# Attention with a gated expert layer on eight cores: tasks placed in other slots, row statistics in three parts, the gate's sum as two

## The chip, the cores and the metric

One Trainium2 chip, all 8 of its cores. Every core runs the same program on its own order of the batches, and no core waits for another. The metric is the device time of the slowest core in microseconds (us), median of several runs.

## The reference

The input x holds 8 batches of 256 tokens of 128 features. It is normed by rows; then an attention with 16 heads of 8 features is iterated three times, and an expert layer picks in each of 8 groups one of 64 hidden units by the largest logit. The result is x + attention * silu(expert).

```python
x = L0_attn_x
xn = _layernorm(x, axis=-1)
s = _L0_attn_ref(xn, ...)                    # 3 rounds
g = _silu(_L0_ffn_ref(xn, ...))
x = x + s * g
...
# one round of the attention
qp = qcur @ lq_w.T + lq_b
sq = _ln(qp, lnc_w)
scores = jnp.einsum('bhqd,bhkd->bhqk', sq, sk) * inv_sqrt_e
probs = jax.nn.softmax(scores, axis=-1)
out = jnp.einsum('bhqk,bhkd->bhqd', probs, vp)
qcur_n = jnp.where(upd, qcur + iter_out, qcur)
...
# the expert layer
lr = xf @ m1
mask_logits = jnp.einsum('bl,lxy->bxy', lr, m2) + mb
quant_mask = jnp.argmax(mask_logits, axis=-1)
mid = jnp.einsum('ai,aji->aj', xf, w)        # w: the picked columns
res = jnp.einsum('ai,aij->aj', jax.nn.relu(mid), v) + b2
```

How the rounds end depends on the mean change of all batches. A core therefore runs seven of the eight batches in its first two rounds, and in the third the one that it writes.

## The kernel before, in words

The program `straight` is written engine by engine (`block.vector`, `block.scalar`, ...), each with its own loop over the same 56 **slots** (`for i in range(NG)`), tied by semaphores. A slot is one group of 4 heads for one batch and one round (a *step* of `STEPS`, 4 slots each, 2 in two of them).

In slot i TensorE issues in this order: the scores of group i (`scores`, 8 matmuls into 4 of the 6 banks of `sc`), the tasks that `EARLY[i]` names, the weighted sums of group i - 2 (`outputs`, 16 matmuls into one of the two banks of `pp`), the tasks that `LATE[i]` names. ScalarE takes the exponential of each group in two instructions into `e_sb`. The scores of group i + 1 need the first exponential of group i to be done, since they write its banks again, so TensorE is never much more than one group ahead.

A **task** is a small piece of work that runs beside the attention: TensorE writes a bank, VectorE reads it in `consume`. All tasks share the one bank of `pp` that the running step does not accumulate in (`bank_of`; the banks swap roles from step to step, `window`). So TensorE holds a task back until the reader of the task before it is done (`used`), holds the first task of a window back until the step's sums were copied out (`outputs_out`, `o_copied`), and holds the first `outputs` of a new step back until the last task of the window before was read.

The kinds of task: `p` projects 128 tokens (read in two instructions); `kq` turns the normed keys and queries of a batch (two), `q` those of a later round (two), both then stored and loaded again by DMA for the scores; `t` turns a step's result back to tokens (a reciprocal and a product). Of the expert layer and the end: `x` (normed rows turned), `lr`, `lg` (logits, two), `f`, `m`, `h`, `rh` and `rs` (the two halves of the second product), `a`, `s`, `y`. `rh` and `rs` stand in one window, accumulate in the same bank, and only `rs` is read, into `gate`. `f` turns the picks, `h` counts them.

The norms of keys and queries run in stages at slots counted back from their task (`LEADS`, `before`): GpSimd squares (`square`, `update`), VectorE sums (`variance`, `variance_of`), ScalarE guesses a root (`guess_of`, two short instructions behind the slot's exponentials), GpSimd refines it (`refine`, four steps, then `q_n`), VectorE scales the keys (`normed_keys`, stage `WEIGHED`). ScalarE's queue is in order, so a guess whose input is late holds up the next exponentials; VectorE's is in order too.

`row_stats(3)` makes the statistics of the last six tiles of rows: six `bn_stats`, six `bn_aggr` and the scaling L1936 on VectorE in slot 8, a guess (`guess_rows(3)`) on ScalarE in slot 9, three steps of `row_scales(3)` on VectorE in slot 10. `gated` turns `gate` into a silu on VectorE (a reciprocal of 256 columns) ahead of `s`.

```python
for i in range(NG):                    # TensorE
    scores(i)
    for task in EARLY.get(i, []):
        do(task)
    if i >= LAG:
        outputs(i - LAG)
    for task in LATE.get(i, []):
        do(task)
```

Of the kernel before, what the change touches and what calls it, by code (L numbers as in the profile page):

```python
# [132 lines left out]
EARLY = {2: [("p", 7)], 3: [("pick", 1)], 4: [("kq", 2)], 7: [("kq", 3)], 8: [("t", 0)], 12: [("t", 1)],  # L133
# [4 lines left out]
LATE = {5: [("pick", 2)], 6: [("b", 0)], 9: [("x", 0)], 10: [("p", 8)], 11: [("q", (1, 0))], 14: [("t", 2)],  # L138
# [1381 lines left out]
def straight(nc, flag, x, x_t, x_rows, layers, mixes, pick, cols, rows, m2, ident_bf, first_hit, out):  # L1520
    sems = []
    ctx = ExitStack()
    with ctx:
# [348 lines left out]
        def _(dve):  # L1872
# [312 lines left out]
            def consume(task):  # L2185
                kind, i = task
                if kind == "p":
                    later_tile(i)
                elif kind == "pick":
                    pick_out(i, 1)  # L2190
                elif kind == "kq":
                    set_out(i)
                elif kind == "q":
                    queries_out(i)
                elif kind == "t":
                    tokens(i)
# [87 lines left out]
        def _(pool):  # L2284
# [201 lines left out]
            for i in range(NG):  # L2486
# [24 lines left out]
        def _(act):  # L2511
# [123 lines left out]
        def _(pe):  # L2635
# [67 lines left out]
            def do(task):  # L2703
# [310 lines left out]
```

## Time and profile before

| | us |
|---|---|
| median of 3 runs | 160.12 (159.03 to 160.33) |
| the profiled execution: its time | 160.03 |
| its span, slowest core (core 1) | 157.8 |
| spans of the eight cores | 156.1 to 157.8 |
| TensorE busy, share of the span | 83% |
| ScalarE busy | 78% |
| VectorE busy | 58% |
| GpSimd busy | 48% |

The trace below is that of the profiled execution on its slowest core, in us from the first instruction. The rest of its time, 2.2 us, lies around the span. PE is TensorE's matmuls, PEld its weight loads, DVE VectorE, ACT ScalarE, POOL GpSimd, SPq the queue of SyncE. The engines are busy for much of the time but none all the time, so the profile is read by stretches: which engine sets the next slot, and for whom it waits.

### The profile page before, as it was taken

To read this page: it belongs to the slowest core of one execution; us is meant where nothing else is said; L and a number is where in the kernel's file an instruction comes from. 1 tells how busy PE (TensorE), PEld (TensorE's weight loads), DVE (VectorE), ACT (ScalarE), POOL (GpSimd) and SP (SyncE) were. 2 spreads that over 40 slices of the span, in tenths; PEclk is the share of its full clock that TensorE was granted. 3 is DMA by queue.
4 is the path that set the end of the run, shared out by engine and by line. 5 is a ranking of instruction groups with operands and counts; after the bars stand their busy time and mean duration, and the time that the engine had idled before them with its cause. 6 is when DMAs were issued, how large, how long until landed. Compare 5 with 4: busy or idle time off the path is not lost.

```text
span 157.8 us, 4238 instructions; the slowest of 8 cores (156.1 to 157.8 us)
## 1 busy us (share of the span) xinstructions
PE 131.7 (83%) x1622; PEld 62.1 (39%) x1622; DVE 91.0 (58%) x235; ACT 123.6 (78%) x175; POOL 75.0 (48%) x181
## 2 busy tenths in 40 slices
PE   7877889997967987999799796788998999879820
PEld 7851355345432333433333342343433353433310
DVE  6659866563795663653875556446464544573440
ACT  3245559999789799898988789968999988998500
POOL 3841658676655388445065167874532731101100
PEclk9999699999999999999999999999999999999995
DMA  5379512542632301344040450236422213023000
GB/s 142 95 191 288 180 27 54 161 131 89 178 110 66 113 24 50 88 139 127 20 118 2 137 133 0 71 98 194 115 69 71 66 37 100 0 71 100 4 0 19
DMA packets 22714, 14.49 MB, mean 92 GB/s; under 512 B 1693, under 2 KB 21725, under 8 KB 22686
## 3 DMA queue, kind: packets, MB, share of 16 engines
q1 hardware_dynamic: 22398, 13.87, 30.5%
q10 hardware_dynamic: 288, 0.28, 0.7%
q8 instruction: 14, 0.23, 0.7%
q14 instruction: 14, 0.11, 0.3%
HBM read 8.64 MB, written 5.51 MB: 90 GB/s over the span
## 4 chain that ended last, share of the span: by engine, by line
PE 52%; DVE 19%; ACT 9%; POOL 9%; issue 6%; DVEq 0%; POOLq 0%
PE f_pp L2637 33%; PE f_sc L2637 11%; ACT f_e_sb L2618 6%; PE f_pp L2733 5%; PE f_pp L2688 2%; DVE f_kq_parts L2044 2%; DVE f_kq_parts L2046 2%; PE f_pp L2727 2%; POOL f_q_n L1714 2%; DVE f_stat L1924 1%; POOL f_sq L2353 1%; DVE f_qk L1976 1%; DVE f_xt L2180 1%; POOL f_qk L2362 1%; DVE f_gm L2152 1%
## 5 line engine op out<-in xcount | busy, mean ns | idle before, releaser
L2618 ACT ACTIVATE f_e_sb<-f_sc 128x1024 f32<-128x1024 f32 x112 | 106.8, 1026 | 11.6 <-PE f_sc L2637 11.2
L2637 PE MATMUL f_pp<-f_e_sb,f_v_sb 128*32 128x256 f32 (+1 forms) x896 | 59.4, 383 | 2.9 <-issue 1.9
L2637 PEld LDWEIGHTS f_pp<-f_e_sb,f_v_sb 128*32 128x32 f32 (+1 forms) x896 | 22.3, 102 | 27.7 <-issue 13.1
L2637 PE MATMUL f_sc<-f_kq_res 32*128 32x256 f16 x448 | 22.3, 272 | 2.3 <-ACT f_e_sb L2618 2.0
L2637 PEld LDWEIGHTS f_sc<-f_kq_res 32*128 32x128 f16 x448 | 6.9, 92 | 21.9 <-issue 10.8
L2467 POOL TENSOR_TENSOR f_d_new<-f_o_new,f_kept 128x256 f32<-128x256 f32 x5 | 3.6, 727 | 22.6 <-DVE f_o_new L2088 22.6
L2733 PE MATMUL f_pp<-f_mix_s,f_o_t 128*128 128x128 f32 x56 | 9.4, 287 | 4.0 <-DVE f_kq_parts L2046 1.4
L2083 DVE RECIPROCAL f_rden<-f_pp 128x32 f32<-128x32 f32 (+1 forms) x15 | 5.2, 345 | 12.3 <-PE f_pp L2733 12.3
L2071 DVE COPY f_o_t<-f_pp 128x512 f32<-128x512 f32 (+1 forms) x15 | 9.7, 650 | 3.2 <-PE f_pp L2637 2.8
L2424 POOL TENSOR_TENSOR f_qk<-f_qk,f_kept 128x128 f32<-128x128 f32 (+1 forms) x16 | 6.7, 440 | 7.9 <-DVE f_kept L2098 7.6
L2637 PE MATMUL f_sc<-f_w_all,f_xt 128*128 128x512 f32 x12 | 7.8, 779 | 2.6 <-ACT f_v_sb L2551 1.7
L2733 PEld LDWEIGHTS f_pp<-f_mix_s,f_o_t 128*128 128x128 f32 x56 | 5.9, 141 | 9.5 <-DVE f_o_t L2071 2.8
L2637 PE MATMUL f_pp<-f_w_all,f_xt 128*128 128x512 f32 x16 | 9.0, 644 | 0.0
L1976 DVE SCALAR_TENSOR_TENSOR f_qk<-f_pp,f_y,f_bias 128x256 f32<-128x256 f32 x8 | 3.9, 484 | 7.3 <-PE f_pp L2637 7.3
L2353 POOL TENSOR_TENSOR f_sq<-f_qk 128x512 f32<-128x512 f32 x5 | 5.2, 1040 | 4.0 <-DVE f_v_sb L1990 3.9
L2044 DVE CAST f_kq_parts<-f_pp 128x512 f16<-128x512 f32 x6 | 4.2, 692 | 4.7 <-PE f_pp L2688 4.7
L2061 DVE CAST f_q_parts<-f_pp 128x256 f16<-128x256 f32 x8 | 3.4, 423 | 5.6 <-PE f_pp L2727 5.6
L2727 PE MATMUL f_pp<-f_mix_s,f_q_n 128*128 128x128 f32 x16 | 3.4, 295 | 3.0 <-POOL f_q_n L1714 2.2
L2362 POOL TENSOR_TENSOR f_qk<-f_qk,f_wkd 128x256 f32<-128x256 f32 x7 | 5.1, 729 | 1.5 <-DVE f_q_n L1714 1.1
L2403 POOL TENSOR_TENSOR f_qk<-f_qk,f_bias 128x256 f32<-128x256 f32 (+1 forms) x8 | 5.6, 695 | 0.0
L2637 PE MATMUL f_pp<-f_ones 128*128 128x128 f32 x20 | 4.6, 429 | 1.0 <-POOL f_ones L2286 1.0
L2429 POOL TENSOR_TENSOR f_squ<-f_qk 128x256 f32<-128x256 f32 x8 | 4.9, 614 | 0.6
(192 smaller groups left out, 193.8 us busy)
## 6 DMA issues: line engine op xcount, KB each, us to landing
f_kq_res<-f_q_scr SPq DMA_DIRECT2D x12, 256.0 KB, 2.9
f_q_scr<-f_q_parts SPq DMA_DIRECT2D x16, 128.0 KB, 2.2
f_q_scr<-f_kq_parts SPq DMA_DIRECT2D x12, 128.0 KB, 2.1
f_k_scr<-f_kq_parts SPq DMA_DIRECT2D x6, 256.0 KB, 2.4
f_kq_res<-f_k_scr SPq DMA_DIRECT2D x4, 256.0 KB, 3.7
f_row_s<-in_rows SPq DMA_DIRECT2D x1, 608.0 KB
f_xt<-in_x_t SPq DMA_DIRECT2D x1, 384.0 KB, 6.2
f_x_sb<-in_x_rows SPq DMA_DIRECT2D x1, 384.0 KB, 7.1
```

What stands on the lines that cost most here:

```text
L1976: return dve.scalar_tensor_tensor(qk[:, :, t, :], pj[:, 0:2 * D].rearrange("p (a d) -> p a d", a=2), y12[:, t:t + 1], bias[:, 0:2 * D].rea ...
L2044: dve.tensor_copy(high, bank).then_inc(kq_high, 1)
L2071: dve.tensor_copy(o_t[:, s % 2, some], pp[:, s % 2, some]).then_inc(o_copied, 1)
L2083: steps.done(dve.reciprocal(over, slots[:, :, :, VA - 1]))
L2353: pool.tensor_tensor(sq[:, b % 2], both, both, ALU.mult).then_inc(squared, 1)
L2362: steps.done(pool.tensor_tensor(keys, keys, wkd[:, :].unsqueeze(1).to_broadcast([P, QT * H, HD]), ALU.mult))
L2403: steps.done(pool.tensor_tensor(qc[:, tiles, some], qc[:, tiles, some], by.to_broadcast([P, QT, HALVES[b] * D // 2]), ALU.add))
L2424: last = pool.tensor_tensor(changed[:, :, :, x_], changed[:, :, :, x_], by[:, :, :, x_, :, HD:], ALU.add)
L2618: act.activation(e_sb[:, n % EUNITS, :].rearrange("p (a x) -> p a x", a=UNIT), sc[:, ring(UNIT * n):ring(UNIT * n) + UNIT, :], ACT.Exp, sc ...
L2637: return pe.matmul(out_, l, r, start=start, stop=stop)
L2727: last = pe.transpose(bank[:, q * P:(q + 1) * P], q_n[:, m % 2, q, :], id_s)
L2733: last = pe.transpose(bank[:, (2 * q + u) * P:(2 * q + u + 1) * P], o_t[:, i % 2, u * T + q * P:u * T + (q + 1) * P], id_s)
```

## The change

Four things change. The two tables place the tasks in other slots, and many that stood in `EARLY` now stand in `LATE`; `LEADS` follows for three of the `q`. VectorE's loop now does `normed_keys` between a slot's early and late tasks, where it did it behind both. `row_stats(3)` is taken apart: `bn_stats` of two, three and one tiles in slots 2, 3 and 4, the rest in slot 6, the guess in slot 6, the scaling in slot 7; the same three steps for the core's own rows move from slots 4, 6, 7 to 3, 4, 7. And `rh` is now read by itself into `gate`, so that `rs` starts a sum of its own, which VectorE adds to `gate`.

```diff
-EARLY = {2: [("p", 7)], 3: [("pick", 1)], 4: [("kq", 2)], 7: [("kq", 3)], 8: [("t", 0)], 12: [("t", 1)],
...
+EARLY = {2: [("p", 7)], 3: [("pick", 1)], 4: [("kq", 2)], 7: [("kq", 3)], 8: [("t", 0)], 9: [("p", 8)],
...
-OWN = [task for task in ORDER if task[0] in ("b", "x", "lr", "lg", "f", "m", "h", "rs", "a", "s", "y")]
+OWN = [task for task in ORDER if task[0] in ("b", "x", "lr", "lg", "f", "m", "h", "rh", "rs", "a", "s", "y")]
...
-         ("q", (1, 0)): (3, 2, 1, 1, 1), ("q", (1, 3)): (5, 4, 3, 3, 2), ("q", (1, 1)): (4, 3, 2, 2, 1)}
+         ("q", (1, 0)): (3, 2, 1, 1, 1), ("q", (1, 1)): (4, 3, 2, 2, 1),
+         ("q", (1, 5)): (4, 3, 2, 2, 1), ("q", (1, 6)): (4, 3, 2, 2, 1)}
...
                 if kind == "rs":
+                    last = dve.tensor_tensor(gate, bank[:, 0:T], gate, ALU.add)
+                if kind == "rh":
                     last = dve.tensor_scalar(gate, bank[:, 0:T], col["b2"], None, ALU.add)
...
-                if i == 10:
-                    row_scales(3)
-                for task in TASKS.get(i, []):
+                for task in EARLY.get(i, []):
+                    consume(task)
+                for b in sets(i, WEIGHED):
+                    normed_keys(b)
+                if i == 6:
+                    row_variances(3)
+                for task in LATE.get(i, []):
                     consume(task)
...
-                if i == 8:
-                    row_stats(3)
-                for b in sets(i, WEIGHED):
-                    normed_keys(b)
+                if i == 2:
+                    dve.wait_ge(x_in[3], 16)
+                    row_sums(range(8, 10))
+                if i == 3:
+                    row_sums(range(10, 13))
+                if i == 4:
+                    row_sums(range(13, SNT))
+                if i == 7:
+                    row_scales(3)
...
-                if i == 9:
+                if i == 6:
                     guess_rows(3)
...
-                if i == SLOT["x", 0] - 3:
+                if i == SLOT["x", 0] - 6:
                     act.wait_ge(own_scaled, 1)
...
                 if kind in ("rh", "rs"):
 
-                    pe.wait_ge(own_used, OWN_OF["h", 1] + 1)
-                    for f in range(0, FT // 2) if kind == "rh" else range(FT // 2, FT):
-                        last = mm(bank[:, 0:T], w2_s[:, f * D:(f + 1) * D], hh[:, f, :], start=f == 0, stop=f == FT - 1)
+                    first = 0 if kind == "rh" else FT // 2
+                    pe.wait_ge(own_used, OWN_OF["h", first // 2] + 1)
+                    for f in range(first, first + FT // 2):
+                        last = mm(bank[:, 0:T], w2_s[:, f * D:(f + 1) * D], hh[:, f, :], start=f == first,
+                                  stop=f == first + FT // 2 - 1)
```

Where the tasks stand now, slot by slot, early ones with an E (a `q` by round and batch):

| slots | before | now |
|---|---|---|
| 9 to 17 | x 9; p8 10; q10 11; t1 E12; p9 E13; t2 14; q11 E16; p10 E17 | p8 E9; x 10; q10 11; t1 E12; p9 E13; t2 14; p10 15; q11 16; lr 17 |
| 18 to 28 | kq4 18; lr 19; t3 E20; p11 E21; lg0 22; q12 23; t4 E24; p12 E25; lg1 26; kq5 27; t5 E28 | kq4 18; t3 19; p11 20; lg0 E21; t4 22; q12 23; p12 24; lg1 E25; kq5 26; t5 27; f E28 |
| 29 to 37 | p13 E29; t6 30; q20 E32; f E33; kq6 34; m0 35; t7 E36; q13 E37 | p13 E29; t6 30; q20 31; q13 32; kq6 34; m0 35; t7 36; h0 E37 |
| 38 to 46 | m1 38; t8 39; q14 E41; t9 42; h0 43; t10 44; h1 45; q15 E46; rh 46 | t8 38; q14 39; m1 40; h1 E41; t9 42; q15 E43; t10 44; rh 45; a 46 |
| 47 to 53 | rs E47; a 48; t11 49; q16 E50; s E51; t12 52; y 53 | rs E47; t11 48; q16 49; s 50; t12 52; y 53 |

TensorE around the first of the two `lg` (slots 20 to 22). The rows are instructions in their order: `f_sc<-f_kq_res` is a slot's scores, `f_e_sb,f_v_sb` its outputs, `f_w_all` a `p`, `f_m_s,f_lr_t` the `lg`, `f_o_t` a `t`. Before:

```order
L2733 MATMUL f_pp<-f_mix_s,f_o_t 128x128 x4
L2637 MATMUL f_pp<-f_e_sb,f_v_sb 32x256 x8
L2637 MATMUL f_sc<-f_kq_res 128x256 x8
L2637 MATMUL f_pp<-f_w_all,f_xt 128x512
L2637 MATMUL f_pp<-f_e_sb,f_v_sb 16x256 x8
L2637 MATMUL f_sc<-f_kq_res 128x256 x8
L2637 MATMUL f_pp<-f_e_sb,f_v_sb 32x256 x8
L2637 MATMUL f_pp<-f_m_s,f_lr_t 128x512
```

and now:

```order
L2743 MATMUL f_pp<-f_mix_s,f_o_t 128x128 x4
L2647 MATMUL f_sc<-f_kq_res 128x256 x8
L2647 MATMUL f_pp<-f_e_sb,f_v_sb 32x256 x8
L2647 MATMUL f_pp<-f_w_all,f_xt 128x512
L2647 MATMUL f_sc<-f_kq_res 128x256 x8
L2647 MATMUL f_pp<-f_m_s,f_lr_t 128x512
L2647 MATMUL f_pp<-f_e_sb,f_v_sb 16x256 x8
```

Between the `p` and the `lg` stood two outputs and one scores; now one scores stands there.

VectorE in slots 16 to 18, where `f_q_parts<-f_pp` is the reader of a `q`, `f_kn` is `normed_keys`, `f_lr_t` the reader of `lr`, `f_o_t` `outputs_out`. Before:

```order
L2061 CAST f_q_parts<-f_pp 128x256
L2063 TENSOR_TENSOR f_q_parts<-f_pp,f_q_parts 128x256
L1714 TENSOR_TENSOR f_kn<-f_qk,f_yy 128x32x7
L1976 SCALAR_TENSOR_TENSOR f_qk<-f_pp,f_y,f_bias 128x2x128
L1990 TENSOR_SCALAR f_v_sb<-f_pp,f_y 128x16x15
L2071 COPY f_o_t<-f_pp 128x512
L2044 CAST f_kq_parts<-f_pp 128x2x256
```

and now:

```order
L1989 TENSOR_SCALAR f_v_sb<-f_pp,f_y 128x16x15
L1713 TENSOR_TENSOR f_kn<-f_qk,f_yy 128x32x7
L2060 CAST f_q_parts<-f_pp 128x256
L2062 TENSOR_TENSOR f_q_parts<-f_pp,f_q_parts 128x256
L2145 COPY f_lr_t<-f_pp 64x256
L2070 COPY f_o_t<-f_pp 128x512
L2043 CAST f_kq_parts<-f_pp 128x2x256
```

`normed_keys` of batch 4 moved from behind the reader of `q11` to ahead of it; `p10` is read before both.

## Rows read from the trace of the kernel before

**Rows 1.** Page of the profile: span, busy time of each engine, granted clock.

```profile
span 157.8 us, 4238 instructions; the slowest of 8 cores (156.1 to 157.8 us)
...
PE 131.7 (83%) x1622; PEld 62.1 (39%) x1622; DVE 91.0 (58%) x235; ACT 123.6 (78%) x175; POOL 75.0 (48%) x181
...
PEclk9999699999999999999999999999999999999995
```

**Rows 2.** Timeline of ScalarE: start us, us, line, operation, tiles, count, idle before, releaser.

```profile
45.63 0.21 ACT L2519 ACTIVATE f_l<-f_v 128x6 f32<-128x6 f32 x1 [0.65 <-DVE f_v L1936]
...
45.98 1.01 ACT L2618 ACTIVATE f_e_sb<-f_sc 128x1024 f32<-128x1024 f32 x1
...
64.24 3.85 ACT L2618 ACTIVATE f_e_sb<-f_sc 128x1024 f32<-128x1024 f32 x4 [0.41 <-PE f_sc L2637]
...
89.91 1.94 ACT L2618 ACTIVATE f_e_sb<-f_sc 128x1024 f32<-128x1024 f32 x2 [0.76 <-PE f_sc L2637]
...
109.13 1.94 ACT L2618 ACTIVATE f_e_sb<-f_sc 128x1024 f32<-128x1024 f32 x2 [0.50 <-PE f_sc L2637]
...
111.44 9.27 ACT L2618 ACTIVATE f_e_sb<-f_sc 128x1024 f32<-128x1024 f32 x10
...
142.56 5.60 ACT L2618 ACTIVATE f_e_sb<-f_sc 128x1024 f32<-128x1024 f32 x6 [0.89 <-PE f_sc L2637]
```

**Rows 3.** Timeline of TensorE, slot 17, which holds a `p`.

```profile
61.44 0.40 PE L2637 MATMUL f_sc<-f_kq_res 32*128 32x256 f16 x8
61.77 1.12 PE L2637 MATMUL f_pp<-f_w_all,f_xt 128*128 128x512 f32 x2
62.82 1.06 PE L2637 MATMUL f_pp<-f_e_sb,f_v_sb 128*16 128x256 f32 x16
63.81 0.40 PE L2637 MATMUL f_sc<-f_kq_res 32*128 32x256 f16 x8
```

**Rows 4.** Timeline of TensorE, matmuls that waited in line for a bank or operand.

```profile
67.30 0.65 PE L2637 MATMUL f_pp<-f_xn_t,f_row_s 128*64 128x256 f32 x2 [0.19 <-DVE f_kq_parts L2046]
...
77.80 0.66 PE L2733 MATMUL f_pp<-f_mix_s,f_o_t 128*128 128x128 f32 x4 [0.64 <-DVE f_q_parts L2063]
...
87.89 0.66 PE L2733 MATMUL f_pp<-f_mix_s,f_o_t 128*128 128x128 f32 x4 [1.18 <-DVE f_kq_parts L2046]
...
96.94 0.41 PE L2727 MATMUL f_pp<-f_mix_s,f_q_n 128*128 128x128 f32 x2 [1.18 <-POOL f_q_n L1714]
...
103.03 0.44 PE L2688 MATMUL f_pp<-f_mix_s,f_kn 128*128 128x128 f32 x2 [1.47 <-DVE f_o_t L2071]
...
140.53 1.07 PE L2637 MATMUL f_pp<-f_e_sb,f_v_sb 128*32 128x256 f32 x16 [0.84 <-DVE f_s_sb L2169]
```

**Rows 5.** Timeline of VectorE.

```profile
63.40 0.46 DVE L1990 TENSOR_SCALAR f_v_sb<-f_pp,f_y 128x240 f32<-128x240 f32 x1
...
101.95 0.42 DVE L2051 TENSOR_REDUCE f_varu<-f_squ 128x32 f32<-128x256 f32 x1 [1.99 <-POOL f_squ L2429]
...
137.57 1.75 DVE L2180 RECIPROCAL f_xt<-f_xt 128x256 f32<-128x256 f32 x1
```

**Rows 6.** Timeline of GpSimd.

```profile
44.85 0.72 POOL L2409 TENSOR_TENSOR f_d_new<-f_kept,f_bias 128x256 f32<-128x256 f32 x1
...
79.73 0.29 POOL L1727 TENSOR_TENSOR f_nt<-f_yy 128x64 f32<-128x64 f32 x1 [1.06 <-ACT f_yy L2521]
...
80.92 0.32 POOL L1733 TENSOR_TENSOR f_yy<-f_nt,f_yy 128x64 f32<-128x64 f32 x1
```

**Rows 7.** Line L1936, its four instructions: ns min/median/max.

```profile
L1936 DVE TENSOR_SCALAR f_v<-f_mv x4: 170/174/666, 7.3 to 44.9; 128x2 f32<-128x2 f32 x2, 128x4 f32<-128x4 f32 x1, 128x6 f32<-128x6 f32 x1
```

**Rows 8.** Timeline of SyncE's queue: `q11` stored, then loaded.

```profile
61.45 0.87 SPq L1804 DMA_DIRECT2D f_q_scr<-f_q_parts  x2
63.79 0.36 SPq L1808 DMA_DIRECT2D f_kq_res<-f_q_scr  x1
```

**Rows 9.** DMA issues: tile, count, KB each, median us to landing.

```profile
f_kq_res<-f_q_scr SPq DMA_DIRECT2D x12, 256.0 KB, 2.9
```

More of the change, by code:

```diff
@@ L130 @@
 ENOUGH = 1.0 + 1e-4
-EARLY = {2: [("p", 7)], 3: [("pick", 1)], 4: [("kq", 2)], 7: [("kq", 3)], 8: [("t", 0)], 12: [("t", 1)],
[4 rows of a table removed]
-LATE = {5: [("pick", 2)], 6: [("b", 0)], 9: [("x", 0)], 10: [("p", 8)], 11: [("q", (1, 0))], 14: [("t", 2)],
[4 rows of a table removed]
+EARLY = {2: [("p", 7)], 3: [("pick", 1)], 4: [("kq", 2)], 7: [("kq", 3)], 8: [("t", 0)], 9: [("p", 8)],
+         12: [("t", 1)], 13: [("p", 9)], 21: [("lg", 0)], 25: [("lg", 1)], 28: [("f", 0)], 29: [("p", 13)],
+         37: [("h", 0)], 41: [("h", 1)], 43: [("q", (1, 5))], 47: [("rs", 0)]}
+LATE = {5: [("pick", 2)], 6: [("b", 0)], 10: [("x", 0)], 11: [("q", (1, 0))], 14: [("t", 2)], 15: [("p", 10)],
[5 rows of a table added]
 TASKS = {i: EARLY.get(i, []) + LATE.get(i, []) for i in sorted({*EARLY, *LATE})}
@@ L178, in window @@
     return max([s for s in range(NS) if FIRST[s] + LAG <= i], default=0) if i < NG + LAG else NS
-assert window(SLOT["rh", 0]) == window(SLOT["rs", 0])
 class Steps:
@@ L2196, in consume @@
                     tokens(i)
-                elif kind != "rh":
+                else:
                     own_task(task)
@@ L2252, in _ @@
                     variance(b)
-                if i == 8:
-                    row_stats(3)
-                for b in sets(i, WEIGHED):
-                    normed_keys(b)
+                if i == 2:
[7 more added lines that the diff above has]
+                    row_scales(3)
                 for u in updates(i, SUMMED):
                     variance_of(u)
-                if i == SLOT["x", 0] - 5:
+                if i == SLOT["x", 0] - 7:
                     own_variances()
@@ L2494, in _ @@
                     update(u)
-                if i == SLOT["x", 0] - 2:
+                if i == SLOT["x", 0] - 3:
                     own_normed()
@@ L2707, in do @@
                 before = [t for t in ORDER if SLOT[t] <= slot and ORDER.index(t) < ORDER.index(task)
-                          and window(SLOT[t]) == window(slot) and t[0] != "rh"]
+                          and window(SLOT[t]) == window(slot)]
                 if before:
```

13 rows, old and new, of tables (EARLY, LATE) are left out of this document.

## The prediction, made before the change was run

> **What bounds the kernel now.** I read the page first, then ScalarE's and TensorE's timelines slot by slot, then who ended each wait. No engine is full: TensorE 83%, ScalarE 78% [rows 1]. Two engines take turns at setting the next slot. Where nothing is late, ScalarE does: ten exponentials in 9.27 us, so two start every 2 x (9.27 - 1.02) / 9 = 1.83, or every 111.44 - 109.13 = 2.31 when a guess stands behind them [rows 2]. TensorE's pass takes 0.33 for the scores and 0.99 for the outputs, 1.32, plus its task: a `p` adds 1.05 and makes it 2.37, and the exponentials follow the scores by 64.24 - 63.81 = 0.43 [rows 2, 3]. So a slot lasts as long as the longer of the two, and TensorE, which can be only a little ahead, cannot save up for a long pass. A `p` in a slot with a guess is nearly free (2.37 against 2.31); alone it costs 0.54. 56 x 1.83 would be 102 us; the exponentials take longer than that because of such passes and because of waits inside them: TensorE stands before a task until the reader of the task before is done, before it goes on to outputs and scores [rows 4]. The reader of a `q` keeps an early task of the next slot waiting 0.64, that of a `kq` 1.18, but a late task after a late `kq` only 0.19, since outputs and scores lie between [rows 4].
>
> **The change, part by part.** I follow the start of the exponentials at five slots of the trace, 45.98 (slot 10), 64.24 (18), 89.91 (29), 111.44 (38) and 142.56 (53) [rows 2], and work out for each stretch what waits go and come. A minus is time saved.
>
> *Slots 0 to 9: -0.5.* ScalarE stood 0.65 for L1936 and then took 0.35 for the guess itself ahead of slot 10 [rows 2]: 1.0, which goes when the statistics are done by slot 6. The six `bn_stats` fall into idle time of VectorE (58% busy [rows 1]) in slots 2 to 4; were they last there, they would cost their own time, at most about 0.3 a slot. The guess for the core's own rows now stands in slot 4, where ScalarE sets the pace, and costs 2.31 - 1.83 = 0.48 there; from slot 7 on TensorE sets it and takes that in. What comes back: `p8` (1.05) stands in slot 9 instead of `x` (some 0.4, two of the four turns that take 0.66 in [rows 4]), 0.65 less about 0.15 of slack. So -1.0 + 0.5.
>
> At slot 6 the trace shows a price from two sides. L1936 took 0.666 at 44.93, exactly while GpSimd ran L2409 (0.72 from 44.85), and 0.17 the other times [rows 6, 7]. The "GPSIMD Engine Reference" of the Trainium skill (section 1, Specifications) states that GpSimd's SBUF interfaces are shared with VectorE and contend; by that, L1936 beside GpSimd's work in slots 6 and 7 would again take 0.67 and hold up the reader of `b`, TensorE's `kq3` and the guess, and the sum would be 158.1 instead of 157.6. I take 0.17, as the median row has it and the GpSimd steps then due are short ones; 0.67 - 0.17 = 0.5 stays for the range.
>
> *Slots 10 to 17: 0.* `q10` still waits for ScalarE, GpSimd and itself; the chain moves as a whole. `p10` goes from slot 17 to slot 15, under a guess: -0.5. But `normed_keys` of batch 4 now stands ahead of the reader of `q11` on VectorE and waits for GpSimd's refine. The nearest chain, batch 5's, takes 80.92 + 0.32 - 79.73 = 1.51 after the guess [rows 6]. So `q11` is read about 0.7 late, `lr` behind it waits as long, +0.5.
>
> *Slots 18 to 28: +1.3.* Before, TensorE waits here 0.64 + 1.18 [rows 4] and four times about 0.19 (67.30 stands for them), 2.6 in all. Now two `lg` are early tasks behind a late `p`. The readers of a `p` end 63.40 + 0.46 - 62.82 = 1.04 after it, only the scores (0.33) lie between, so each `lg` waits 0.75 [rows 3, 5]; at the second, `normed_keys` of batch 5 stands ahead of the `p`'s reader on VectorE and adds 0.6 by the same chain of 1.51. `f` behind `t5` waits as an early task behind a late one, 0.65 as the `q` row has it. Five more waits of about 0.25 (outputs of a new step behind the reader of `lr`, `lg0`, `lg1`; `t` behind `kq`, twice). That makes 0.75 + 1.35 + 0.65 + 1.25 = 4.0. `q11`, read late, is also loaded late: 61.45 to 63.79 for the stores and 2.9 for the load make 5.2 from reading to landing [rows 8, 9], and slot 20 asks for it about 5.0 after: +0.25. So 4.25 - 2.6 = 1.65 more, of which 0.35 falls under guesses (slots 19, 23, 27, 28).
>
> *Slots 29 to 37: -2.4.* Gone: 1.18 for `q20`, which is now due later than GpSimd has it; 1.47 before `kq6`, where VectorE stood 1.99 in `variance_of` for GpSimd while the copy of the step's sums was queued behind it, so that TensorE waited for the copy; and 0.6 of small waits around `m0` and `t7` [rows 4, 5]. `f` leaves (0.55), `h0` comes (0.35). New: `h0` early behind `t7` 0.65, `m0` 0.25, and about 0.3 before `kq6`, since its keys come after the refine of `q13`, which GpSimd now does first. -3.25 - 0.2 + 1.2 = -2.25; a `q` less in a long pass makes it -2.4.
>
> *Slots 38 to 52: -0.8.* `h1` behind `m1` and `q15` behind `t9` become early tasks behind late ones, 0.55 and 0.65; `rh` and `rs` stand in the same slots as now or one earlier. In slot 52 the outputs waited 0.84 for the reader of `s`, which waited for the reciprocal (1.75) in `gated` [rows 4, 5]; with `gated` a slot earlier and the reader of `s` in slot 51, which has no task, nothing waits, and the slots 49 to 52 run at ScalarE's 1.83: about -2.0. The second sum adds one addition of 256 columns to idle VectorE and no matmul; its cover is a slot and a half until `gated`, and without it some 0.4. That `rh` no longer shares a bank with `rs` lets `a` stand between them. -2.0 + 1.2 = -0.8.
>
> After slot 53 the order is the same. The last `q` lands about when slot 54 asks, at most 0.1 late.
>
> Sum: -0.5 + 0 + 1.3 - 2.4 - 0.8 = -2.4, off the profiled execution's 160.03: **157.6 us**. That execution is 0.09 below the median of the runs, so nothing is converted. About 1% is what a measurement here tells from no change.
>
> **The rivals.**
>
> *The wait before `kq6` returns (159.1).* GpSimd refines `q13` and then batch 6; `normed_keys`, the reader of `q13`, the copy of the sums follow on VectorE in that order, with only a few tenths to spare before TensorE. If GpSimd is late by what it was before, the 1.47 comes back. For it: two refines follow each other there. Against: the squares are made earlier.
>
> *VectorE stops four times for GpSimd (slower: 161.6).* `normed_keys` now stands ahead of the late readers in slots 6, 16, 24 and 32, and each time the bank stays held while VectorE waits. I have put 1.5 us for that already. If GpSimd's refines come 1 us later than worked out, in each of the four, TensorE takes all of it: +4.0. The point is 0.6 a place; beyond it the gain is gone. For it: GpSimd's queue is in order and pieces of other batches stand in front. Against: it is busy only 48% [rows 1], and the chain of 1.51 is short.
>
> *VectorE never has to stop there (156.1).* If the refined keys are there when VectorE comes, the 1.5 goes.
>
> **How the numbers follow.** Forecast 157.6: 0.52. `kq6` again: 0.17, which is within 1%. VectorE stopped: 0.13, in half of it over 1% slower, in half within. Never stopped: 0.15. The rest, 0.03, a late load in slot 20 or 54. Faster by over 1% (under 158.4): most of the forecast's share and that of the last rival, 0.64; within 1%: 0.27; slower: 0.09. The range runs from 155.8, the last rival and a little more, to 160.3, which takes in the 0.5 for L1936, the wait before `kq6` and half of the slower rival.
>
> **What would show it.** In the profile after: ScalarE's guess of 6 elements near 38, no wait of 0.65 ahead of slot 10, and slot 10 near 45.5; TensorE waiting 0.7 to 1.4 before each `lg` (128x512 from `f_m_s`) for VectorE; slot 29 later than before, near 90.8; at most 0.5 of wait before `kq6` near 102; no wait behind `f_s_sb`; slot 53 near 140.2. Wrong would be a first stretch that is not shorter, `lg` without wait, or a wait of over 1 us before `kq6`; a granted clock that falls inside the loop, where it is at nine tenths or more throughout now [rows 1], would undo the whole sum.

## The result, and the profile after

| | before | after |
|---|---|---|
| median of 4 runs, us | 160.23 (159.03 to 161.38) | 165.93 (163.91 to 166.82) |
| ratio after / before, 95% interval | | 1.024 (1.018 to 1.031) |
| the profiled execution: its time | 160.03 | 163.91 |
| spans of the eight cores | 156.1 to 157.8 | 154.6 to 161.8 |

The change is slower by 2.4%, where 157.6 us was forecast. (Two of the four runs after, in which the cores of one die ran at a lower clock, are left out of the ratio.) The row of spans is the first thing to read: before, all cores agree within 1.7 us; after, they lie 7.2 apart, though all run the same instructions. What was added depends on times that differ from core to core.

The page after, slowest core (core 6): span, busy time, granted clock, and the chain that ended last by engine.

```profile
span 161.8 us, 4239 instructions; the slowest of 8 cores (154.6 to 161.8 us)
...
PE 134.5 (83%) x1622; PEld 62.1 (38%) x1622; DVE 91.6 (57%) x236; ACT 123.3 (76%) x175; POOL 75.3 (47%) x181
...
PEclk9999999999996999999987999999959999999996
...
PE 34%; ACT 17%; DMA 16%; DVE 15%; POOL 6%; issue 6%; SPq 2%; ACTq 0%; DVEq 0%; POOLq 0%
```

Busy times tell nothing new. The clock row does: at nine tenths through the loop before [rows 1], it now dips three times. And transfers, which held no share of the chain before, now hold 16%.

The forecast's stretches, from the starts of ScalarE's exponentials on each core (us; forecast as a change, the rest as lengths):

| slots | forecast | before, any core | after, core 1 | after, core 6 | after, eight cores |
|---|---|---|---|---|---|
| 0 to 10 | -0.5 | 22.1 | 21.37 | 21.39 | 21.3 to 21.4 |
| 10 to 18 | 0 | 18.3 | 18.20 | 19.81 | 18.2 on three, 19.8 on five |
| 18 to 29 | +1.3 | 25.7 | 27.90 | 29.43 | 27.4 to 29.4 |
| 29 to 38 | -2.4 | 21.5 | 19.00 | 19.04 | 19.0 |
| 38 to 53 | -0.8 | 31.1 | 30.19 | 34.35 | 30.2 to 34.4 |
| sum | -2.4 | 118.7 | 116.7 | 124.0 | |

Core 1, with the shortest span (154.6), is 2.0 below the kernel before, close to the 2.4 forecast. Core 6 is 5.3 above, in the same program. (Its span rose by 4.0 only, since its slot 0 began 1.4 earlier; before and after, the cores begin it at 21.9 to 23.9.)

ScalarE's timeline after, core 6: the guess of the rows, the slots 10, 18, 29, 38, and slots 40 and 41 with their waits.

```profile
36.76 0.21 ACT L2529 ACTIVATE f_l<-f_v 128x6 f32<-128x6 f32 x1
...
43.85 1.02 ACT L2628 ACTIVATE f_e_sb<-f_sc 128x1024 f32<-128x1024 f32 x1 [0.56 <-PE f_sc L2647]
...
63.66 1.94 ACT L2628 ACTIVATE f_e_sb<-f_sc 128x1024 f32<-128x1024 f32 x2 [0.35 <-PE f_sc L2647]
...
93.09 1.94 ACT L2628 ACTIVATE f_e_sb<-f_sc 128x1024 f32<-128x1024 f32 x2
...
112.13 3.85 ACT L2628 ACTIVATE f_e_sb<-f_sc 128x1024 f32<-128x1024 f32 x4 [0.35 <-PE f_sc L2647]
118.64 1.94 ACT L2628 ACTIVATE f_e_sb<-f_sc 128x1024 f32<-128x1024 f32 x2 [2.66 <-PE f_sc L2647]
122.28 1.94 ACT L2628 ACTIVATE f_e_sb<-f_sc 128x1024 f32<-128x1024 f32 x2 [1.70 <-PE f_sc L2647]
```

The 0.65 before the guess [rows 2] is gone, as forecast. New are 2.66 and 1.70 behind slot 38, in which ScalarE waits for scores. TensorE's timeline, core 6, tells why:

```profile
47.54 0.41 PE L2737 MATMUL f_pp<-f_mix_s,f_q_n 128*128 128x128 f32 x2 [1.03 <-POOL f_q_n L1713]
...
48.93 0.66 PE L2743 MATMUL f_pp<-f_mix_s,f_o_t 128*128 128x128 f32 x4 [0.65 <-DVE f_q_parts L2062]
49.51 1.93 PE L2647 MATMUL f_pp<-f_e_sb,f_v_sb 128*32 128x256 f32 x16
...
51.92 1.62 PE L2647 MATMUL f_pp<-f_w_all,f_xt 128*128 128x512 f32 x2
...
68.89 0.40 PE L2647 MATMUL f_sc<-f_kq_res 32*128 32x256 f16 x8 [1.17 <-DMA f_kq_res<-f_q_scr]
...
72.36 1.13 PE L2647 MATMUL f_pp<-f_m_s,f_lr_t 65*128 65x512 f32 x2 [0.69 <-DVE f_v_sb L1989]
...
82.42 1.12 PE L2647 MATMUL f_pp<-f_m_s,f_lr_t 65*128 65x512 f32 x2 [1.27 <-DVE f_v_sb L1989]
...
118.00 0.61 PE L2647 MATMUL f_sc<-f_kq_res 32*128 32x256 f16 x8 [2.63 <-DMA f_kq_res<-f_k_scr]
118.54 1.93 PE L2647 MATMUL f_pp<-f_e_sb,f_v_sb 128*32 128x256 f32 x16
```

Two things stand here that the forecast did not have, and one that it had smaller. The scores of slot 40 wait 2.63 for the load of batch 6's keys. Behind waits, outputs that take 1.06 or 1.07 [rows 3, 4] take 1.93: half the clock. And the scores of slot 20 wait 1.17 for q11's queries, where 0.25 was forecast. The windows around the first place with half the clock, core 6 (each row: the stretch and its length; the busy time and, as x, the instructions of PE, PEld, DVE, ACT and POOL; the granted clock, 1 being 2.4 GHz; the DMA share; GB/s):

```profile
48.00:50.00 2.00, 1.35 (x20) 0.68 (x16) 1.20 (x3) 1.77 (x3) 0.08 (x1) 0.88 0.10 31
50.00:52.00 2.00, 2.00 (x25) 0.55 (x17) 1.04 (x2) 0.25 (x1) 0.77 (x2) 0.50 0.34 100
52.00:54.00 2.00, 2.00 (x14) 0.76 (x18) 0.34 (x1) 1.94 (x2) 0.72 (x2) 0.76 0.50 131
```

TensorE stood 1.03 and 0.65 next to each other, then ran at 1.2 GHz (a granted clock of 0.50) while ScalarE starved. This happens on cores 2, 3, 4, 6 and 7, where slots 12 and 13 take 6.5 to 6.6, and not on 0, 1 and 5, where they take 5.0, although the two waits are as long there. The clock also falls behind the single wait of 1.27 in slot 25 on three cores, and behind that of slot 39 on three. In the profile of the kernel before, waits of 1.18 and 1.47 [rows 4] were followed by no fall on any core.

SyncE's queue, core 6, slots 32 to 40: stores and loads of q20, q13 and kq6 in turn.

```profile
99.94 0.87 SPq L1803 DMA_DIRECT2D f_q_scr<-f_q_parts  x2
103.87 0.36 SPq L1807 DMA_DIRECT2D f_kq_res<-f_q_scr  x1
104.28 1.09 SPq L1803 DMA_DIRECT2D f_q_scr<-f_q_parts  x2
107.76 0.36 SPq L1807 DMA_DIRECT2D f_kq_res<-f_q_scr  x1
108.18 1.00 SPq L1803 DMA_DIRECT2D f_q_scr<-f_kq_parts  x2
109.22 0.58 SPq L1798 DMA_DIRECT2D f_k_scr<-f_kq_parts  x1
113.82 0.37 SPq L1807 DMA_DIRECT2D f_kq_res<-f_q_scr  x1
114.45 0.36 SPq L1807 DMA_DIRECT2D f_kq_res<-f_k_scr  x1
```

Every load waits for its own stores to land, and whatever stands behind it waits too. VectorE had read kq6 at 106.37; its stores start 1.81 later, when q13's load has been issued, and take 6.25 until the last has landed. On the eight cores they start 1.0 to 2.2 after the reading and take 4.2 to 6.3 (core 1 has 0.96 and 4.23); before, with q13 behind kq6, they started 0.03 after it and took 3.3 to 3.4. From reading to the last landing of the loads it takes 11.6 us here and 8.9 to 11.4 on the other cores; before, 7.5 to 8.3.

### The profile page after: what moved, and what is told of

Its sections match the earlier page's. It is cut to its first block, busy times and chain, and to the rows that moved or that the text cites. A ratio compares the mean times of both kernels' runs of the same rounds, so it can differ in the third digit from the quotient of the medians.

```text
span 161.8 us, 4239 instructions; the slowest of 8 cores (154.6 to 161.8 us)
## 1 busy us (share of the span) xinstructions
PE 134.5 (83%) x1622; PEld 62.1 (38%) x1622; DVE 91.6 (57%) x236; ACT 123.3 (76%) x175; POOL 75.3 (47%) x181
## 4 chain that ended last, share of the span: by engine, by line
PE 34%; ACT 17%; DMA 16%; DVE 15%; POOL 6%; issue 6%; SPq 2%; ACTq 0%; DVEq 0%; POOLq 0%
PE f_pp L2647 22%; ACT f_e_sb L2628 12%; PE f_sc L2647 7%; DMA f_q_scr<-f_q_parts 5%; DMA f_k_scr<-f_kq_parts 3%; PE f_pp L2743 3%; DMA f_layer_s<-in_layers 3%; DMA f_kq_res<-f_q_scr 2%; DMA f_kq_res<-f_k_scr 2%; DVE f_qk L1975 2%; SPq L1803 1%; DVE f_rden L2082 1%; DVE f_kq_parts L2043 1%; DVE f_kq_parts L2045 1%; DVE f_kept L2087 1%
## 5 line engine op out<-in xcount | busy, mean ns | idle before, releaser
L2647 PE MATMUL f_pp<-f_e_sb,f_v_sb 128*32 128x256 f32 (+1 forms) x896 | 62.5, 399 | 1.2 <-issue 0.5
L2647 PEld LDWEIGHTS f_pp<-f_e_sb,f_v_sb 128*32 128x32 f32 (+1 forms) x896 | 23.1, 105 | 28.0 <-issue 11.3
L2647 PE MATMUL f_sc<-f_kq_res 32*128 32x256 f16 x448 | 22.9, 280 | 5.5 <-DMA f_kq_res<-f_k_scr 2.6
L2647 PE MATMUL f_pp<-f_w_all,f_xt 128*128 128x512 f32 x16 | 9.5, 676 | 0.1
L2647 PE MATMUL f_sc<-f_w_all,f_xt 128*128 128x512 f32 x12 | 6.1, 628 | 2.6 <-ACT f_v_sb L2561 1.7
L2381 POOL TENSOR_SCALAR f_hvu<-f_varu 128x32 f32<-128x32 f32 x8 | 1.7, 218 | 13.5 <-DVE f_varu L2050 13.2
L1713 DVE TENSOR_TENSOR f_kn<-f_qk,f_yy 128x224 f32<-128x224 f32 x7 | 2.7, 393 | 6.4 <-POOL f_yy L1732 6.3
```

The source lines that it names most:

```text
L2647: return pe.matmul(out_, l, r, start=start, stop=stop)
```

## The experiments

The theory: (a) SyncE's queue, in which q13 now stands ahead of kq6, makes slots 39 and 40 long; (b) the two waits around q10 let the clock fall. The rivals: VectorE or GpSimd late, as in the forecast's slower rival; the early `lg`. Ratios are to the kernel before, run beside each on the same chip. The diffs of the two tables show only the entries that move.

| kernel | median us | ratio, 95% interval |
|---|---|---|
| sp_order | 160.56 | 1.000 (0.993 to 1.006) |
| fill_q10 | 161.48 | 1.001 (0.994 to 1.008) |
| sp_and_fill | 158.56 | 0.990 (0.976 to 1.004) |
| lg_late | 162.51 | 1.013 (0.993 to 1.034) |
| kq4_held | 159.05 | 0.989 (0.985 to 0.993) |
| q11_early | 159.71 | 0.985 (0.980 to 0.991) |
| held_lg0 | 160.80 | 0.997 (0.992 to 1.001) |
| before_rows | 162.13 | 1.005 (1.001 to 1.009) |
| normed_behind | 156.92 | 0.977 (0.972 to 0.982) |
| hybrid | 157.22 | 0.977 (0.972 to 0.982) |
| hybrid_sp | 158.81 | 0.987 (0.981 to 0.993) |
| joined | 157.03 | 0.982 (0.976 to 0.988) |

**sp_order.** SyncE's loop over the tasks, and nothing else:

```diff
-            for kind, which in ORDER:
+            stored = [task for task in ORDER if task != ("q", (1, 3))]
+            stored.insert(stored.index(("kq", 6)) + 1, ("q", (1, 3)))
+            for kind, which in stored:
```

> The changed kernel with one edit: SyncE's queue stores and loads the keys and queries of batch 6 (kq6) ahead of the queries q13, where the change had put them behind. No engine's work moves. Theory (queue): in the profiled run of the change the stores of kq6 start 108.2 on core 6 because SyncE's queue stands behind q20 and q13, each of which waits for its own stores to land before it loads; the loads land 117.1 and 118.0, and slots 39 and 40 take 8.2 us there against 4.07 on core 1, where the loads landed at 112.06. With this edit slot 39 takes 1.8 to 2.3 on every core, slots 39 and 40 together at most 4.3, and the time falls by 2.5 to 4.2, to about 161.5 (160.5 to 163). Rival (compute): VectorE or GpSimd finish the keys of batch 6 late, the queue is not what holds them; then slots 39 and 40 stay at 5.5 to 8 us and the time stays within 1 us of the changed kernel's. Second rival (transfers): the stores themselves take 5 us because of other traffic; then slot 39 stays above 2.8 on most cores.

Slots 39 and 40 take 4.07 or 4.08 on all eight cores, and the ratio falls from 1.024 to 1.000, some 3.9 us. SyncE's queue, core 6, from q20's load on:

```profile
102.14 0.36 SPq L1807 DMA_DIRECT2D f_kq_res<-f_q_scr  x1
105.99 0.87 SPq L1803 DMA_DIRECT2D f_q_scr<-f_kq_parts  x2
106.91 0.52 SPq L1798 DMA_DIRECT2D f_k_scr<-f_kq_parts  x1
108.33 0.36 SPq L1807 DMA_DIRECT2D f_kq_res<-f_q_scr  x1
109.32 0.36 SPq L1807 DMA_DIRECT2D f_kq_res<-f_k_scr  x1
109.73 1.02 SPq L1803 DMA_DIRECT2D f_q_scr<-f_q_parts  x2
```

The stores of kq6 start 0.03 after its reading (105.96) again and take 3.3 to 3.4 on all eight cores. No engine's work moved, so late compute is out: (a) is shown. How much of it was the late start and how much the slower landing is not separated, since the edit took away both. The clock still falls in slots 12 and 13 on four cores.

**fill_q10.** Four matmuls of ones that nobody reads, into q10's own bank, ahead of its wait:

```diff
                     n, m = UPDATES.index(i), NORMED.index(i)
+                    if n == 0:
+                        keep_clock(bank, 4)
                     pe.wait_ge(u_normed, n + 1)
```

> The changed kernel with one edit: before TensorE's wait for the normed queries of q10 it runs four matmuls of ones into the bank that q10 is about to write, which fill most of a wait of 1.03 us and whose result nobody reads. Theory (clock): slots 12 and 13 take 6.0 to 6.6 us on the five cores whose TensorE fell to half clock there (2, 3, 4, 6, 7) and 5.0 on the three others only because of the 1.03 and 0.65 us of standing still next to each other. With the wait filled, slots 12 and 13 take 5.0 to 5.2 on all eight cores and no core's granted clock falls in that stretch; the time falls by 1 to 1.6. Rival (late input): the slots are long because an input is late; then the filling changes nothing, and slots 12 and 13 stay above 6 us on some cores.

TensorE, core 4, one of the five that fell:

```profile
46.29 1.16 PE L2647 MATMUL f_pp<-f_ones 128*128 128x128 f32 x8
47.29 0.44 PE L2739 MATMUL f_pp<-f_mix_s,f_q_n 128*128 128x128 f32 x2
...
48.71 0.66 PE L2745 MATMUL f_pp<-f_mix_s,f_o_t 128*128 128x128 f32 x4 [0.65 <-DVE f_q_parts L2062]
49.30 1.07 PE L2647 MATMUL f_pp<-f_e_sb,f_v_sb 128*32 128x256 f32 x16
```

The wait of 0.65 stands, the outputs behind it take 1.07, and slots 12 and 13 take 4.8 to 5.0 on all eight cores. The normed queries of q10 came no earlier (3.53 to 3.55 after the start of slot 10, as after the change). So (b) is shown for the first wait: without it, the 0.65 that is left lowers the clock on no core. Whether the 1.03 would do it alone is not shown. The time fell by more than the 1.6 that this explains; in this profile no core falls behind slot 25 either, which the edit doesn't touch, so part of that gain may be chance.

**sp_and_fill**, both edits.

> Both edits, SyncE's order and the filled wait before q10. If the queue and the clock are the two that the forecast missed, the losses add up: slots 12 and 13 at 5.0 to 5.2, slots 39 and 40 at most 4.3, on all cores; the time is 4 to 5.5 below the changed kernel's, 159 to 161, about that of the kernel before, which leaves the clock's fall near slot 25 on some cores and the load of q11 in slot 19 as what is above the forecast of 157.6. By the rival theories (late compute) it stays above 163.

158.6, a little better than expected. Seven cores span 154.1 to 154.7, the eighth, whose clock falls behind slot 25, 156.0. With both causes out, the seven take 116.3 to 117.1 from slot 0 to 53, 1.6 to 2.4 less than the kernel before, against the 2.4 forecast; the interval of the ratio still takes in 1.

**lg_late**: `lg` 0 and 1 from `EARLY` to `LATE` of their slots.

```diff
-         12: [("t", 1)], 13: [("p", 9)], 21: [("lg", 0)], 25: [("lg", 1)], 28: [("f", 0)], 29: [("p", 13)],
+         12: [("t", 1)], 13: [("p", 9)], 28: [("f", 0)], 29: [("p", 13)],
...
+        21: [("lg", 0)],
...
+        25: [("lg", 1)],
```

> The changed kernel with one edit: the two lg go from early tasks of slots 21 and 25 to late tasks of the same slots, behind the outputs. Theory (forecast's own price): slots 21 and 25 lose their waits of 0.75 and 1.27 for the readers of p11 and p12, so slot 21 falls from 3.13 to about 2.4 and slot 25 from 3.6 (4.1 to 4.6 where the clock fell behind it) to about 2.4, with some 0.3 given back to the outputs behind them, and no clock falls in slots 25 and 26: the stretch from slot 18 to 29 falls from 27.4 to 29.4 to about 26.0 on all cores, the time by 1.2 to 2.5. Rival: normed_keys of batch 5 holds the reader of p12 anyway, and the wait only moves on to kq5 or f: the stretch stays above 27.

A miss; the rival held. Slot 21 falls from 3.13 to 2.37, slot 25 to 2.4 to 2.6, but slot 22 rises from 2.27 to 3.26 (4.45 on one core, where the clock falls) and slot 26 from 2.23 to 3.21; the stretch takes 27.5 to 29.7. Both waits only moved on, to the first outputs of the next step. TensorE, core 1, slots 22 and 26:

```profile
74.09 1.07 PE L2647 MATMUL f_pp<-f_e_sb,f_v_sb 128*32 128x256 f32 x16 [1.27 <-DVE f_hot L2153]
...
84.10 1.07 PE L2647 MATMUL f_pp<-f_e_sb,f_v_sb 128*32 128x256 f32 x16 [1.23 <-ACT f_e_sb L2628]
```

**kq4_held**: sp_and_fill, with q11's load kept alone.

```diff
                 sp.wait_ge(kq_taken, b)
+                if b == 4:
+                    sp.wait_ge(q_loaded[UPDATES.index((1, 1))], 16)
```

> The changed kernel with SyncE's order and the filled wait as in sp_and_fill, and one edit more: SyncE stores the keys and queries of batch 4 only when the load of q11 has landed. The stores of kq4 start 2.0 us after q11's load was issued and run beside it; q11's load then takes 3.6 to 3.9 us, where the median load took 2.9, and slot 19 takes 2.84 to 3.48 in sp_and_fill, where ScalarE and TensorE need 2.31. Theory (transfers side by side): alone, the load takes 2.9 or less, slot 19 falls to 2.4 to 2.7 on all cores, and kq4, which is due in slot 24, is still there in time; the stretch from slot 18 to 29 falls from 27.6 to 28.2 to about 27.2, the time by 0.3 to 0.9, to about 158. Rival (q11 is read late by VectorE, nothing else): the load takes as long as before and slot 19 stays at 2.8 to 3.5. Second rival: kq4's load becomes late, and slot 23 grows above 2.4.

The theory fell: slot 19 takes 2.9 to 3.7, no better. Core 1: the stores of kq4 now start after the load has landed, and the load still takes from 62.77 to 66.93, 4.2 us.

```profile
62.77 0.36 SPq L1807 DMA_DIRECT2D f_kq_res<-f_q_scr  x1
67.01 0.87 SPq L1803 DMA_DIRECT2D f_q_scr<-f_kq_parts  x2
```

The transfers of core 1 in that stretch, by queue (packets, MB, share of 16 engines):

```profile
q1 hardware_dynamic: 528, 0.26, 25.4%
q8 instruction: 1, 0.02, 3.2%
```

Beside the load runs one packet of 16 KB with code (the `instruction` queue q8), from 62.89 for 2.2 us. On all eight cores such a packet, and no other transfer, runs beside this load, which takes 3.4 to 4.2. Whether the packet is what holds it is taken up below.

**q11_early**: sp_and_fill, with `q11` an early task of slot 16.

```diff
-        16: [("q", (1, 1))], 17: [("lr", 0)],
+        17: [("lr", 0)],
...
+         16: [("q", (1, 1))],
```

> As sp_and_fill, and one edit more: q11 goes from a late task of slot 16 to an early one of the same slot, where the kernel before had it. It is read about 1 us earlier (the outputs of a slot, 0.99), so slot 19 falls from 2.84 to 3.48 to 2.31 to 2.5 if the lateness of q11's reading is what costs; TensorE pays for it in slot 16 with a wait of about 0.7 for the reader of p10 and, if VectorE stands at normed_keys of batch 4 for GpSimd, up to 1.5. So slot 15 or 16 grows by 0.5 to 1 and the time stays within 0.7 us of sp_and_fill's. Rival (the price is the transfer's alone): slot 19 stays at 2.8 or more and the time rises by 0.5 to 1.

The reading of q11 starts 0.8 after the slot's first exponential instead of 2.15, but its load takes 3.5 to 5.2, and slot 19 is 2.31 on one core and 2.6 to 3.7 on seven: the reading gains what the load loses.

**held_lg0**: kq4_held, with `lg` 0 late in slot 21.

```diff
-         21: [("lg", 0)], 25: [("lg", 1)],
+         25: [("lg", 1)],
...
+        21: [("lg", 0)],
```

> As kq4_held, and lg0 a late task of slot 21 instead of an early one (lg1 stays early: moved behind the outputs, its wait only moved on to slot 26). Slot 21 should take 2.37 instead of 3.13, as in lg_late, with nothing given back in slot 22; with slot 19 at 2.4 to 2.7 the stretch from slot 18 to 29 takes about 26.4, and the time is about 157.3 (156.5 to 158.2), 2% below the kernel before: ratio 0.975 to 0.985. Rival: the wait for the reader of p11 moves on to slot 22 or 23, and the time stays at that of kq4_held.

Slot 21 takes 2.37 as expected, but slot 22 rises to 3.26 (4.35 on one core), as it had in lg_late: the rival held. Slot 19 takes 2.7 to 3.7, and the clock falls in slot 22 on one core and in slot 25 on another. The time is not better than kq4_held's.

**before_rows**: the kernel before, with the statistics in three parts, `p8` early in slot 9, `x` in slot 10.

```diff
+         9: [("p", 8)],
...
-LATE = {5: [("pick", 2)], 6: [("b", 0)], 9: [("x", 0)], 10: [("p", 8)],
+LATE = {5: [("pick", 2)], 6: [("b", 0)], 10: [("x", 0)],
...
-                if i == 8:
-                    row_stats(3)
+                if i == 2:
+                    dve.wait_ge(x_in[3], 16)
+                    row_sums(range(8, 10))
...
```

> The kernel before with one part of the change alone: the statistics of the last rows in slots 2 to 7, p8 an early task of slot 9 and x in slot 10; every other task, LEADS, normed_keys and rh and rs as in the kernel before. The ten slots from 0 to 10 fall from 22.1 to 21.3 or 21.4. If the clock theory holds, this part brings the fall with it: p8 no longer stands between TensorE's waits, q10 waits 1.0 instead of 0.17 ahead of the 0.65 of t1, and on some cores (none to six of eight) slots 12 and 13 take 6.6 instead of 5.0. The slowest core then lies at 0.7 below to 0.9 above the kernel before: ratio 0.995 to 1.006. Rival (the clock falls for another reason, later in the changed kernel): slots 12 and 13 take 5.0 on all cores, and the time falls by 0.7, ratio 0.995 or less. The stretches from slot 18 on are as in the kernel before, within 0.1.

On cores 3, 5 and 7 slots 12 and 13 take 6.5 to 6.6; the other cores take 5.0 or less. The first stretch falls to 21.5 to 22.0, less than expected. TensorE, core 5:

```profile
49.09 0.41 PE L2736 MATMUL f_pp<-f_mix_s,f_q_n 128*128 128x128 f32 x2 [1.03 <-POOL f_q_n L1714]
...
50.48 0.89 PE L2742 MATMUL f_pp<-f_mix_s,f_o_t 128*128 128x128 f32 x4 [0.65 <-DVE f_q_parts L2063]
51.29 1.93 PE L2646 MATMUL f_pp<-f_e_sb,f_v_sb 128*32 128x256 f32 x16
```

So the part that was to win 0.5 loses 0.5% by itself: moving `p8` away opens the wait before q10, and the clock takes back more than the statistics gave.

**normed_behind**: sp_and_fill, with `normed_keys` behind the late tasks again.

```diff
-                for b in sets(i, WEIGHED):
-                    normed_keys(b)
                 if i == 6:
                     row_variances(3)
                 for task in LATE.get(i, []):
                     consume(task)
+                for b in sets(i, WEIGHED):
+                    normed_keys(b)
```

> As sp_and_fill, and one edit more: VectorE does normed_keys behind a slot's late tasks again, as in the kernel before. In the changed kernel VectorE stood 1.60 for GpSimd ahead of the reader of q11 and 1.56 ahead of that of p12. Theory (forecast's own price for the order on VectorE): q11 is read 1.2 us earlier, so slot 19 takes 2.31 to 2.5 and the wait of lr (0.62) goes, lg1 waits 0.7 instead of 1.27: the stretch from 18 to 29 falls from 27.6 to 28.2 to about 26.4, the time by 1.0 to 1.8, to about 157. Rival: kq4, kq5 or kq6 then wait for their keys, which come behind the readers: slots 18, 26 or 34 grow by 0.5 or more and the time stays within 0.5 of sp_and_fill.

The time fell as expected, slot 19 did not quite (2.6 to 3.2). Much of the gain came in slots 17, 18 and 25 (0.47, 0.23 and 0.58 in the median of the cores), and slot 7 gave 0.4 back. VectorE, core 0, reads q11 first and then does `normed_keys`:

```profile
58.98 0.42 DVE L2062 CAST f_q_parts<-f_pp 128x256 f16<-128x256 f32 x1 [0.77 <-PE f_pp L2741]
59.44 0.42 DVE L2064 TENSOR_TENSOR f_q_parts<-f_pp,f_q_parts 128x256 f16<-128x256 f32 x1
59.84 0.39 DVE L1713 TENSOR_TENSOR f_kn<-f_qk,f_yy 128x224 f32<-128x224 f32 x1
```

**hybrid, hybrid_sp, joined.** hybrid is sp_and_fill with the tasks of slots 11 to 28 where the kernel before had them, and `f` in slot 33:

```diff
-         12: [("t", 1)], 13: [("p", 9)], 21: [("lg", 0)], 25: [("lg", 1)], 28: [("f", 0)], 29: [("p", 13)],
+         12: [("t", 1)], 13: [("p", 9)], 16: [("q", (1, 1))], 17: [("p", 10)], 20: [("t", 3)], 21: [("p", 11)],
+         24: [("t", 4)], 25: [("p", 12)], 28: [("t", 5)], 29: [("p", 13)],
...
```

> The changed kernel with SyncE's order and the filled wait as in sp_and_fill, and the tasks of slots 11 to 28 (and f, in slot 33) where the kernel before had them: lg0 and lg1 late in slots 22 and 26, q11 early in 16, p10 early in 17. Theory (the sum of the stretches): 21.4 from slot 0 to 10, 18.1 to slot 18, 25.7 to slot 29 as in the kernel before (sp_and_fill: 27.6 to 28.2), 19.0 to 19.3 to slot 38, 30.2 to slot 53, in all 4.1 to 4.4 less than the kernel before, so 156.3 to 157.2, ratio 0.970 to 0.982, the fastest of all; slot 19 at 2.31 and no granted clock that falls from slot 18 to 38. Rival (the new early statistics or q13 and q20 earlier are what lengthens the middle): the stretch from 18 to 29 stays above 27, and the time at 158 or more.

The stretches are 21.4, 18.2, 25.67, 20.4 and 30.2; only the fourth missed, by 1.1, since `f` waits 0.99 for q13's reader. The clock stays up on the slowest core's page and the spans, 153.3 to 154.0, agree again:

```profile
span 153.4 us, 4254 instructions; the slowest of 8 cores (153.3 to 154.0 us)
...
PEclk9999999999999999999999999999999999999985
```

hybrid_sp is hybrid without the filled wait:

```diff
-                    if n == 0:
-                        keep_clock(bank, 4)
```

> As hybrid without the filled wait before q10. Theory (clock): the cores whose TensorE falls to half clock behind the waits of q10 and t1 (three to five of eight) take 6.6 us for slots 12 and 13 instead of 5.0 and end 1.6 us later, the others not; the time is 1 to 1.6 above hybrid's. Rival (the filling costs what it saves): as fast as hybrid.

1.0% slower than hybrid, as the clock theory has it; the intervals touch only at their ends.

joined is hybrid with VectorE's order of normed_behind, and `f` in slot 28:

```diff
-        27: [("kq", 5)],
+        27: [("kq", 5)], 28: [("f", 0)],
...
-        33: [("f", 0)],
```

> As hybrid, and two edits more: f a late task of slot 28 instead of slot 33, and normed_keys behind the late tasks, as in normed_behind. In hybrid slot 33 kept f waiting 0.99 for the reader of q13, and the stretch from slot 29 to 38 took 20.4; without f there and with the q13 read earlier it takes 18.8 to 19.0. The stretch from 18 to 29 pays for f with 0.4 to 0.6 and takes 26.1 to 26.3 instead of 25.7. If the stretches add up, the ten cores' slots from 0 to 53 take 114.2 to 114.7 against 115.9 in hybrid and 118.7 in the kernel before, and the time is 155.5 to 156.5, ratio 0.965 to 0.975, below both hybrid and normed_behind (0.977). Rival: f waits as long in slot 28, for the reader of t5, or kq6 for its keys, and nothing is won over hybrid.

Slots 0 to 53 take 115.4, less than hybrid's 115.9 but not the 114.2 to 114.7 expected: the first stretch gave 0.2 back and the fourth took 19.3. The time can't be told from hybrid's or normed_behind's. hybrid, normed_behind and joined beat the kernel before by 1.8 to 2.3%.

## Why the prediction was wrong

**The step that failed most** is "Slots 38 to 52: -0.8". It adds up tasks and banks and leaves out what kq6 issues. q13 moved from slot 37 to 32, past kq6 in SyncE's queue, and kq6's stores wait behind q13's round to memory: they start 1.0 to 2.2 late and land slower. The term that is missing costs nothing on core 1 (30.19, so -0.9) and +4.2 on core 6. The rows for it were there: 5.2 us from reading to landing for one `q` [rows 8, 9], and in the trace before kq6's keys landed at 113.08 for scores at 114.67, 1.6 to spare. The rival "the wait before `kq6` returns" looked at the task, which TensorE did in time, not at its load; a late load had 0.03 of the chances, and for slots 20 and 54 only. That core 1 lands so near the -0.8 is partly luck: the slots 49 to 52 gave -1.35 where -2.0 was forecast, and the slots 38 to 48 cost 0.43 where it had 1.2.

**The second** is "Slots 10 to 17: 0 ... the chain moves as a whole". The time of the chain is right (18.20 on core 1). But the wait that moved ahead of q10 (0.17 before, 1.03 after) stands next to the 0.65 of `t1`, and on five cores the clock falls: +1.5. The last sentence of the prediction named a falling clock as what would undo the sum, but gave it no chance and no place. Filling the first wait took the +1.5 away on every core.

**Slots 18 to 28: +1.3** came out as +1.7 to +3.8. The waits were sized well: 0.69 and 1.27 ahead of the two `lg` (0.75 and 1.35 forecast; for the first its own rows give 1.04 - 0.33 = 0.71), 1.62 of VectorE before `normed_keys` (1.51). (The sign "slot 29 ... near 90.8" is 90.7 by its own terms.) q11's load was undersized: 0.25 forecast, 0.2 to 1.1 in slot 19. On three cores a clock fall behind slot 25 adds to it. With the tasks of these slots where they had been (hybrid), the stretch takes 25.7 again.

**Slots 0 to 9 and 29 to 37** were right: -0.7 (-0.5 forecast) and -2.5 (-2.4), on every core. The slower rival, VectorE stopped for GpSimd by 1 us more than priced, did not happen: in normed_behind, without that order, the slots 0 to 53 take 114.7 to 115.5, about 1.7 less than on the seven cores of sp_and_fill, where the forecast had put 1.5.

At slot 6 the value 0.17 held. VectorE's scaling of the rows, core 6:

```profile
36.55 0.17 DVE L1935 TENSOR_SCALAR f_v<-f_mv 128x6 f32<-128x6 f32 x1
```

GpSimd then ran steps on 128x2 that took 0.19 to 0.20, and the four instructions of this line took 0.170 to 0.185. But the price came up at another place. The same scaling for the core's own rows, L2129, had moved from slot 4 to slot 3, where GpSimd squares; it took 0.96, and 0.95 to 0.96 on all cores, instead of 0.16 before. Core 6:

```profile
30.18 1.03 POOL L2363 TENSOR_TENSOR f_sq<-f_qk 128x512 f32<-128x512 f32 x1
...
30.28 0.96 DVE L2129 TENSOR_SCALAR f_v<-f_mv 128x2 f32<-128x2 f32 x1
```

The "GPSIMD Engine Reference" of the Trainium skill (section 1, Specifications) states that GpSimd shares its SBUF interfaces with VectorE, with contention for VectorE instructions in a 2-port mode or with two SBUF inputs. The 0.96 beside a long GpSimd instruction agrees with that. It cost no time here: slots 3 and 5 take what they took before, within 0.05, and the 0.37 by which slot 4 grew is less than the 0.48 that the forecast put there for the guess.

## What to carry to other kernels

When a task is moved, list for each in-order queue what it passes, the DMA queue first: a load that waits for its own stores to land holds everything behind it, and the price is paid where the later task's data is due. Two short waits that a move brought together (1.03 and 0.65) halved TensorE's clock on some cores here, and then cost more than themselves; look at the clock row, and fill the wait with matmuls that nobody reads if it can't be avoided. When cores that run the same program differ in span, compare the fastest with the slowest stretch by stretch: what differs is what the plan left to chance.

## What the runs showed of the hardware that was not expected

Whether the clock falls at a given place differs from core to core in the same execution. After the change the wait before q10 is 1.02 to 1.04 and that before t1 0.65 on all eight cores, and the clock falls there on five; it does on four in sp_order, on three in before_rows, and on none with the wait filled. What sets these cores apart no run here shows.

The load of queries (256 KB) takes different times by what runs beside it on its core. Over ten of the profiles here (before, after and the first eight of the table), all cores, slots from 10 on: 268 loads with neither a code packet nor another DMA in flight beside them took 2.83 in the median, nine in ten under 3.07; 204 with a code packet only, 3.04, one in ten over 4.00; 279 with other DMAs only, 3.01, one in ten over 3.89; 130 with both, 3.57. "DMA: Bandwidth & Descriptors" of the Trainium skill, in its section on queues, rings and completion order, says that a DMA engine takes turns between its queues packet by packet; the medians agree with that. But this is a comparison of what happened, not a test: that the code packet held q11's load in kq4_held was not shown.
